# Four graph layers on one core: the second layer's aggregation as a four-pass product, one norm scale for two row tiles, parts in a new order

### Which function is being tuned?

```python
def _L1_gnn_ref(x, A_shape, w, a):
    y = x @ w
    s = y @ a
    A = s[..., :, None] + s[..., None, :]
    A = jnp.tanh(A / 8.0) * 8.0
    A = jnp.where(A >= 0, A, 0.1 * A)
    A = jnp.exp(A) * A_shape
    A = A / jnp.sum(A, axis=-1, keepdims=True)
    A = A * jnp.sum(A_shape, axis=-1, keepdims=True)
    return A @ x @ w
...
h = jnp.maximum(_layernorm(x, axis=-1), 0.0)
x = x + _L1_gnn_ref(h, adj, w, a)
```

### What does the change do?

The second layer's aggregation is made by `aggregate` from `alpha` and a new float32 buffer `value`, which shares its place with other buffers; the parts `a_high1`, `a_low1` and `y_low` are gone, and the column of ones is copied into `value` and `value_high` once a graph by ScalarE. A norm's scale is made for two row tiles at once, in the first layer for all four. ORDER is new throughout: it begins at another point of the period, `load_x` stands right behind `store`, and `ctx:3:2` and the output products stand elsewhere among the second layer's parts.

```diff
 ORDER = """
-    load_adj:0:0 inverse:29:2 exp:30:2 negate:31:2 y:1:1 y:2:1 y_copy:0:1 y_copy:1:1 y:3:1 turn:27:2 y_low:0:1
...
-    p_copy:27:2 out2:0:2 p_copy:28:2 store:0:3 s1_copy:0:1 load_x:0:0 p_copy:29:2 scale:30:2 x_out2:0:2
-    t_tanh:0:1 y_low:2:1 t_tanh:1:1 stats3:0:2 t_tanh:2:1 t_pre:0:1 turn:30:2 scale:31:2 p_copy:30:2 t_pre:1:1
-    stats3:1:2 turn:31:2 p_copy:31:2 t_exp:0:1 y_low:3:1 weight:3:2 var3:0:2 rstd3:0:2 t_exp:1:1 alpha1:0:1
-    t_pre:2:1 t_tanh:3:1 norm3:0:2 t_exp:2:1 t_pre:3:1 var3:1:2 stats0:0:0 var0:0:0 alpha1:1:1 stats0:1:0
-    a_high1:0:1 alpha1:2:1 a_low1:0:1 t_exp:3:1 ctx:3:2 a_high1:1:1 out2:1:2 alpha1:3:1 turn_h3:0:2 a_high1:2:1
-    a_low1:1:1 a_low1:2:1 rstd0:0:0 a_high1:3:1 a_low1:3:1 rstd3:1:2 x_out2:1:2 stats3:2:2 var3:2:2 agg1:0:1
...
+    mask:11:2 store:0:3 load_x:0:0 a_high0:2:1 inverse:6:2 turn:4:2 negate:9:2 x_bias:1:2 g_low:3:1 negate:10:2
...
+    mix1:1:1 exp:12:2 u_high:0:1
+    stats0:0:0 negate:14:2 sum1:2:1 inv1:2:1 p_copy:7:2 inverse:12:2 negate:15:2 exp:13:2 u_low:0:1 turn:9:2
...
+    p_copy:30:2 s1_copy:0:1 p_copy:31:2 x_out2:0:2 t_tanh:0:1 t_tanh:1:1 stats3:0:2 t_pre:0:1 var3:0:2
+    stats3:1:2 weight:3:2 t_tanh:2:1 t_exp:0:1 var3:1:2 t_pre:1:1 ctx:3:2 rstd3:0:2 out2:1:2 alpha1:0:1
+    t_tanh:3:1 norm3:0:2 t_exp:1:1 turn_h3:0:2 norm3:1:2 alpha1:1:1 t_pre:2:1 t_pre:3:1 t_exp:2:1 t_exp:3:1
+    x_out2:1:2 alpha1:2:1 alpha1:3:1 stats3:2:2 stats3:3:2 turn_h3:1:2 var3:2:2 var3:3:2 rstd3:1:2 norm3:2:2
+    agg1:0:1 agg1:1:1 inv2:0:1 scale2:0:1 norm3:3:2 x2:0:1 turn_h3:2:2 inv2:1:1 stats2:0:1 scale2:1:1 var2:0:1
...
 """
...
+def rstd_tiles(layer, i):
+    return slice(0, NT) if layer == 0 else slice(2 * i, 2 * i + 2)
...
+        value = sb_shared("value", [P, NT, D + 2])
         value_high = sb("value_high", [P, NT, D + 2], F32R)
...
                 elif name == "agg1":
-                    aggregate3(part, value_high, value_low, ("y_copy", "a_high1"), ("y_low", "a_low1"))
+                    aggregate(part, alpha, value[:, :, 0:D + 1], ("y_copy", "alpha1"))
...
                     act.wait_ge(done["g_ab"], at("g_ab", i, g))
+                    if i == 0:
+                        if g == 0:
+                            act.wait_ge(s_ones, 1)
+                        act.copy(value_high[:, :, D:D + 2], ones[:, :, :])
...
-                elif name in ("a_high0", "a_high1"):
-                    product = "alpha" + name[-1]
-                    act.wait_ge(done[product], at(product, i, g))
+                elif name == "a_high0":
+                    act.wait_ge(done["alpha0"], at("alpha0", i, g))
                     act.copy(alpha_high[:, i, :], alpha[:, i, :]).then_inc(done[name], 1)
...
                     act.wait_ge(done["y"], at("y", i, g))
+                    if i == 0:
+                        act.copy(value[:, :, D:D + 2], ones[:, :, :])
                     act.mul(s8[:, i:i + 1], bank[b][:, D:D + 1], 0.125)
-                    act.copy(value_high[:, i, 0:D], bank[b][:, 0:D]).then_inc(done["y_copy"], 1)
+                    act.copy(value[:, i, 0:D], bank[b][:, 0:D]).then_inc(done["y_copy"], 1)
...
-                    pool.wait_ge(done[f"var{layer}"], at(f"var{layer}", i, g))
-                    pool.tensor_scalar(var_eps[:, layer, i:i + 1], mean_var[layer][:, i, 1:2], LN_EPS, 0.0, ALU.add, ALU.add)\
-                        .then_inc(s_eps, 1)
+                    mine = rstd_tiles(layer, i)
+                    pool.wait_ge(done[f"var{layer}"], at(f"var{layer}", mine.stop - 1, g))
+                    pool.tensor_scalar(var_eps[:, layer, mine], mean_var[layer][:, mine, 1:2].rearrange("p t o -> p (t o)"),
+                                       LN_EPS, 0.0, ALU.add, ALU.add).then_inc(s_eps, 1)
                     eps += 1
                     pool.wait_ge(s_eps, eps)
-                    pool.tensor_tensor(rstd[layer][:, i:i + 1], var_eps[:, layer, i:i + 1], minus_half[:, :], ALU.pow)\
+                    pool.tensor_tensor(rstd[layer][:, mine], var_eps[:, layer, mine], minus_half[:, mine], ALU.pow)\
                         .then_inc(done[name], 1)
...
-                elif name == "y_low":
-                    b = BANKS_OF["y", i, g][0][0]
-                    dve.wait_ge(done["y_copy"], at("y_copy", i, g))
-                    dve.tensor_tensor(value_low[:, i, :], bank[b][:, 0:D], value_high[:, i, 0:D].bitcast(F32),
-                                      ALU.subtract).then_inc(done["y_low"], 1)
```

More of the change, by code:

```diff
@@ L36 @@
 ORDER = """
-    load_adj:0:0 inverse:29:2 exp:30:2 negate:31:2 y:1:1 y:2:1 y_copy:0:1 y_copy:1:1 y:3:1 turn:27:2 y_low:0:1
-    exp:31:2 y_copy:2:1 inverse:30:2 y_copy:3:1 inverse:31:2 scale:29:2 turn:28:2 s1:0:1 y_low:1:1 turn:29:2
-    p_copy:27:2 out2:0:2 p_copy:28:2 store:0:3 s1_copy:0:1 load_x:0:0 p_copy:29:2 scale:30:2 x_out2:0:2
-    t_tanh:0:1 y_low:2:1 t_tanh:1:1 stats3:0:2 t_tanh:2:1 t_pre:0:1 turn:30:2 scale:31:2 p_copy:30:2 t_pre:1:1
-    stats3:1:2 turn:31:2 p_copy:31:2 t_exp:0:1 y_low:3:1 weight:3:2 var3:0:2 rstd3:0:2 t_exp:1:1 alpha1:0:1
@@ L42 @@
-    t_pre:2:1 t_tanh:3:1 norm3:0:2 t_exp:2:1 t_pre:3:1 var3:1:2 stats0:0:0 var0:0:0 alpha1:1:1 stats0:1:0
-    a_high1:0:1 alpha1:2:1 a_low1:0:1 t_exp:3:1 ctx:3:2 a_high1:1:1 out2:1:2 alpha1:3:1 turn_h3:0:2 a_high1:2:1
-    a_low1:1:1 a_low1:2:1 rstd0:0:0 a_high1:3:1 a_low1:3:1 rstd3:1:2 x_out2:1:2 stats3:2:2 var3:2:2 agg1:0:1
-    stats3:3:2 rstd3:2:2 norm3:1:2 var3:3:2 inv2:0:1 scale2:0:1 agg1:1:1 var0:1:0 rstd3:3:2 turn_h3:1:2
-    norm3:2:2 x2:0:1 norm3:3:2 stats0:2:0 turn_h3:2:2 turn_h3:3:2 stats2:0:1 agg1:2:1 inv2:1:1 high3:0:2
@@ L47 @@
[L47 to L86, removed]
@@ L87 @@
-    p_copy:24:1 negate:29:1 exp:28:1 mask:30:1 weight:2:1 turn:25:1 turn:26:1 deg:3:0 inverse:28:1 scale:27:1
-    exp:29:1 ctx:2:1 p_copy:25:1 negate:30:1 scale:28:1 y:0:0 mask:31:1 p_copy:26:1
+    mask:11:2 store:0:3 load_x:0:0 a_high0:2:1 inverse:6:2 turn:4:2 negate:9:2 x_bias:1:2 g_low:3:1 negate:10:2
+    scale:5:2 a_high0:3:1 a_low0:2:1 a_low0:3:1 scale:6:2 v_out:0:2 p_copy:2:2 p_copy:3:2 score:3:2 exp:7:2
+    exp:8:2 turn:5:2 v_out:1:2 hop1:0:1 deg:3:1 inverse:7:2 dinv:0:2 exp:9:2 inverse:8:2 p_copy:4:2 mask:12:2
@@ new lines @@
+    hop1:1:1 negate:11:2 sum1:0:1 negate:12:2 scale:7:2 inverse:9:2 inv1:0:1 mask:13:2 scale:8:2 scale:9:2
+    mix1:0:1 negate:13:2 exp:10:2 turn:6:2 mask:14:2 exp:11:2 turn:7:2 sum1:1:1 p_copy:5:2 p_copy:6:2
+    inverse:10:2 mask:15:2 hop1:2:1 turn:8:2 inv1:1:1 inverse:11:2 scale:10:2 mix1:1:1 exp:12:2 u_high:0:1
+    stats0:0:0 negate:14:2 sum1:2:1 inv1:2:1 p_copy:7:2 inverse:12:2 negate:15:2 exp:13:2 u_low:0:1 turn:9:2
+    mix1:2:1 scale:11:2 score:4:2 exp:14:2 mask:16:2 u_high:1:1 scale:12:2 mask:17:2 u_low:1:1 inverse:13:2
@@ new lines @@
+    hop1:3:1 turn:10:2 sum1:3:1 p_copy:8:2 p_copy:9:2 u_high:2:1 turn:11:2 inv1:3:1 scale:13:2 inverse:14:2
+    negate:16:2 turn:12:2 weight:0:2 mask:18:2 exp:15:2 mix1:3:1 inverse:15:2 exp:16:2 negate:17:2 negate:18:2
+    mask:19:2 inverse:16:2 p_copy:10:2 scale:14:2 u_high:3:1 var0:0:0 p_copy:11:2 score:5:2 u_low:2:1 turn:13:2
+    u_low:3:1 mask:20:2 p_copy:12:2 ctx:0:2 negate:19:2 exp:17:2 inverse:17:2 stats0:1:0 scale:15:2 mask:21:2
+    stats0:2:0 var0:1:0 scale:16:2 p_copy:13:2 x_bias:2:2 exp:18:2 scale:17:2 inverse:18:2 exp:19:2 negate:20:2
@@ new lines @@
+    turn:14:2 hop2:0:1 mix2:0:1 turn:15:2 negate:21:2 mask:22:2 negate:22:2 mask:23:2 inverse:19:2 exp:20:2
+    inverse:20:2 hop2:1:1 p_copy:14:2 turn:16:2 score:6:2 exp:21:2 p_copy:15:2 x1:0:1 inverse:21:2 turn:17:2
+    stats1:0:1 scale:18:2 scale:19:2 exp:22:2 negate:23:2 mix2:1:1 mask:24:2 mask:25:2 negate:24:2 turn:18:2
+    p_copy:16:2 inverse:22:2 exp:23:2 scale:20:2 hop2:2:1 turn:19:2 x1:1:1 turn:20:2 hop2:3:1 mask:26:2
+    scale:21:2 var1:0:1 inverse:23:2 mix2:2:1 mask:27:2 stats1:1:1 var1:1:1 exp:24:2 x1:2:1 mix2:3:1 p_copy:17:2
@@ new lines @@
+    negate:25:2 negate:26:2 exp:25:2 stats1:2:1 p_copy:18:2 scale:22:2 inverse:24:2 p_copy:19:2 turn:21:2
+    turn:22:2 x_bias:3:2 inverse:25:2 x1:3:1 scale:23:2 var1:2:1 p_copy:20:2 turn:23:2 exp:26:2 rstd1:0:1
+    score:7:2 p_copy:21:2 negate:27:2 exp:27:2 inverse:26:2 stats1:3:1 weight:1:2 p_copy:22:2 var1:3:1 rstd1:1:1
+    norm1:0:1 mask:28:2 negate:28:2 norm1:1:1 scale:24:2 turn_h1:0:1 turn_h1:1:1 norm1:2:1 scale:25:2
+    p_copy:23:2 scale:26:2 ctx:1:2 norm1:3:1 mask:29:2 turn_h1:2:1 negate:29:2 turn:24:2 mask:30:2 turn_h1:3:1
@@ new lines @@
+    exp:28:2 weight:2:2 inverse:27:2 mask:31:2 high1:0:1 inverse:28:2 var0:2:0 low1:0:1 negate:30:2 p_copy:24:2
+    load_adj:0:0 turn:25:2 high1:1:1 exp:29:2 exp:30:2 scale:27:2 turn:26:2 low1:1:1 scale:28:2 negate:31:2
+    y:0:1 ctx:2:2 turn:27:2 y:1:1 y:2:1 exp:31:2 turn:28:2 inverse:29:2 p_copy:25:2 stats0:3:0 inverse:30:2
+    y:3:1 p_copy:26:2 y_copy:0:1 p_copy:27:2 scale:29:2 y_copy:1:1 inverse:31:2 y_copy:2:1 p_copy:28:2 turn:29:2
+    scale:30:2 turn:30:2 y_copy:3:1 scale:31:2 s1:0:1 var0:3:0 turn:31:2 out2:0:2 deg:0:0 p_copy:29:2
@@ new lines @@
```

(42 more changed lines are left out.)

### What did one profiled run look like?

One profiled execution on the slowest core, in us unless ns is written; L12 is line 12 of the kernel. 1 busy time (PEld: TensorE's weight loads), 2 busy tenths in 40 slices (PEclk: granted clock), 3 DMA queues, 4 the chain that ended last, 5 costly groups with the idle time before them and its releaser, 6 DMA issues.

```text
span 1622.5 us, 34761 instructions
## 1 busy us (share of the span) xinstructions
PE 1497.5 (92%) x11932; PEld 1248.7 (77%) x11932; DVE 1225.3 (76%) x3961; ACT 1184.1 (73%) x2771; POOL 732.5 (45%) x1607
## 2 busy tenths in 40 slices
PE   6698998989989898998989989898998989989887
PEld 5577887878878687887878878787887878878765
DVE  6677787877778677786877778687786877778663
ACT  4379495986949679495976949679494976949673
POOL 0146363453635436363453636435363453636352
PEclk9799999999999999999999999999999999999999
DMA  5001001010100101001010100101001010100000
GB/s 175 1 1 40 1 2 53 1 53 1 34 20 2 53 1 53 1 2 53 2 54 1 40 14 2 53 1 53 1 2 53 1 54 1 40 27 2 1 14 14
DMA packets 29885, 39.71 MB, mean 24 GB/s; under 512 B 1936, under 2 KB 21008, under 8 KB 29712
## 3 DMA queue, kind: packets, MB, share of 16 engines
q1 hardware_dynamic: 29712, 37.49, 7.4%
HBM read 29.10 MB, written 8.39 MB: 23 GB/s over the span
## 4 chain that ended last, share of the span: by engine, by line
PE 71%; DVE 8%; DMA 7%; ACT 7%; issue 2%; POOL 2%; SPq 0%; POOLq 0%; DVEq 0%; ACTq 0%
PE bank L402 22%; PE bank L527 11%; PE bank L520 7%; PE bank L422 7%; PE bank L434 5%; PE bank L441 5%; PE bank L440 5%; DMA out_dram<-x 5%; PE bank L538 4%; PE bank L461 3%; DMA x<-in_x_dram 3%; PE bank L481 2%; ACT probs_t L696 2%; ACT scores L684 2%; DVE alpha_low L843 2%
## 5 line engine op out<-in xcount | busy, mean ns | idle before, releaser
L755 POOL TENSOR_SCALAR scores<-scores,inverse 128x512 f32<-128x512 f32 x512 | 368.4, 724 | 166.2 <-DVE inverse L923 165.6
L684 ACT ACTIVATE scores<-scores,minus_peak 128x512 f32<-128x512 f32 x512 | 376.4, 746 | 22.6 <-POOL minus_peak L750 20.8
L918 DVE CUSTOM_DVE_ANT_0 scores<-bank,adj 128x512 f32<-128x512 f32 x512 | 339.4, 682 | 66.4 <-PE bank L520 63.4
L527 PE MATMUL bank<-ident,scores 128*128 128x128 f32 x2048 | 292.7, 277 | 16.0 <-DVE value_low L853 11.2
L696 ACT COPY probs_t<-bank 128x512 f32<-128x512 f32 x512 | 293.4, 598 | 7.4 <-PE bank L527 7.4
L527 PEld LDWEIGHTS bank<-ident,scores 128*128 128x128 f32 x2048 | 226.7, 140 | 85.6 <-issue 48.0
L750 POOL TENSOR_SCALAR minus_peak<-peak 128x1 f32<-128x1 f32 x512 | 114.9, 227 | 365.8 <-DVE peak L918 358.8
L736 POOL TENSOR_SCALAR var_eps<-mean_var 128x1 f32<-128x1 f32 x256 | 67.6, 264 | 315.1 <-DVE mean_var L798 310.2
L402 PE MATMUL bank<-wg,ht 128*128 128x258 f32 (+1 forms) x768 | 160.1, 352 | 3.6 <-DVE wg L967 3.6
L740 POOL TENSOR_TENSOR rstd<-var_eps,minus_half 128x1 f32<-128x1 f32 x256 | 151.3, 591 | 21.3
L600 ACT ACTIVATE ht<-bank 128x512 fp32r<-128x512 f32 x128 | 69.5, 595 | 119.1 <-PE bank L461 119.0
(11 more groups left out here) (124 smaller groups left out, 3274.3 us busy)
## 6 DMA issues: line engine op xcount, KB each, us to landing
adj<-in_adj_dram SPq DMA_DIRECT2D x16, 1024.0 KB, 6.0
x<-in_x_dram SPq DMA_DIRECT2D x16, 512.0 KB, 4.0
out_dram<-x SPq DMA_DIRECT2D x16, 512.0 KB, 6.9
probs_t<-in_L_gnn_Wk_dram SPq DMA_DIRECT2D x1, 768.0 KB, 5.9
probs_t<-in_L_gnn_Wv_dram SPq DMA_DIRECT2D x2, 256.0 KB, 7.0
probs_t<-in_L_gnn_W_dram SPq DMA_DIRECT2D x1, 512.0 KB, 7.7
probs_t<-in_L_gnn_bk_dram SPq DMA_DIRECT2D x1, 384.0 KB, 7.5
probs_t<-in_L_gnn_aw_dram SPq DMA_DIRECT2D x1, 256.0 KB, 6.3
```

The lines of the kernel that those rows point to most:

```text
L527: last = pe.transpose(to[:, c * P:(c + 1) * P], scores[:, i % RING, c * P:(c + 1) * P], ident[:, :])
L684: act.activation(scores[:, s, :], scores[:, s, :], ACT.Exp, bias=minus_peak[:, s:s + 1], accum_out=sums[:, s:s + 1]).then_inc(done["exp"], 1)
L755: pool.tensor_scalar(scores[:, s, :], scores[:, s, :], inverse[:, s:s + 1], 0.0, ALU.mult, ALU.add)\
L918: dve.tensor_tensor_reduce(scores[:, s, :], bank[b][:, :], adj[par][:, r, :], MASK_SCALE, LOWEST, ALU.mult, ALU.max, peak[:, s:s + 1]).the ...
```

### What were the times without the change?

| | before |
|---|---|
| median of 3 runs | 1623.25 us (1622.59 to 1623.36) |
| profiled execution | 1624.32 us, span 1622.5 us |
| PE busy | 1497.5 us, 92% |
| PE weight loads busy | 1248.7 us, 77% |
| DVE busy | 1225.3 us, 76% |
| ACT busy | 1184.1 us, 73% |
| POOL busy | 732.5 us, 45% |
| mean granted TensorE clock | 0.974 |

### Did it help?

Change in run time: -4.0%.

The changed kernel takes 1558.64 us (median of 4 runs, 1556.33 to 1559.29) against 1623.30 us before: a ratio of 0.960, 95% interval 0.958 to 0.962, or 64.7 us less. The forecast was 1604 us with a range from 1582 to 1632.

What follows compares the result with a forecast made beforehand. TensorE was taken to bound the kernel; 1.0 for added passes, -2.5 for idle time, +0.3 for a copy gave about -1.2 us a graph, 19 us over 16 graphs: 1604 us, between 1582 and 1632.

Steps and rivals of the forecast that it cites:

- TensorE bounds the kernel: Whole period: TensorE is busy 92.7 us of 97.3 us, so it was taken to set the time.
- one stretch of the period: The 32 us with one graph's attention end and the next's second-layer aggregation; nearly all TensorE idle time, 4.9 us, lies there.
- the four-pass product: Second layer's aggregation on TensorE: 257 columns in four-pass form add about 1.0 us a graph, 16 us in all.
- half the idle time of the stretch: TensorE in the 32 us stretch: of 4.9 us idle, half expected to go, 2.5 us a graph.
- a little of the time at the lower clock: TensorE in the same stretch, granted clock 0.95: a little of this time also goes, with no size of its own.
- moving the context copy: ScalarE: the copy moves ahead of about half the tanh, Prelu and exp work; the first output product had waited 2.58 us.
- the late x load: It landed at 646.1 us, mid-stretch, with VectorE's statistics behind it; now it comes long before them; no separate size.
- a shared norm scale: Norm's chain: one scale for two tiles shortens it; no size given.
- ScalarE's small copies of the ones: ScalarE: a second small copy adds 0.3 us a graph to the net.
- The way to slower: TensorE waits as long, now for the last exp, and pays its added passes in full: 1640 us; slower given 0.25.

### Why was the forecast right in its direction and wrong in its size?

The main cause of the 64.7 us: TensorE, which sets the period, lost most of its waits where one graph's attention ends and the next one's second layer aggregates. On the mean of fourteen periods its idle time fell from 5.0 to 1.4 us, and the period from 97.1 to 92.8 us. This took the new order and the product without a split together. In the old order the product took only 13.6 us off (1609.05 us); in the new order with the split put back, the kernel was 0.3% faster than before instead of 4.0% (1618.40 us, with the splits at one choice of places). The context copy ahead of the exponentials lets TensorE finish the attention early; it can then use the time only if alpha can be multiplied as soon as it is made.

A path from the old kernel to the new one puts sizes to it: product, and store ahead of the adjacency load, 11 us; the context copy and the last probabilities moved ahead of most exponentials, 21 us; the rest of the new order, 15 us; one norm scale for several row tiles, 18 us. The sizes hold for this path alone, since the parts depend on each other. What in the rest of the order makes its 15 us was not taken apart; about 5 of them lie at the start and in the last graph, not in the periods.

Point by point:

- That TensorE bounds the kernel, and that its losses lie in one stretch of the period: right. The period fell by 4.2 us, and its idle time by 3.6.
- That the four-pass product adds about 1.0 us of TensorE's work a graph: right within 0.3 us. A period without a fall of the clock has 90.4 us of busy time with the split (old kernel, store and x load moved), 91.2 us with the product changed as well, and 91.4 us in the changed kernel. The Trainium skill, "FP8 and Floating Point Precision", section TensorE Precision Notes, gives a true FP32 product four passes through the array; the trace agrees, since 257 columns four times at 2.4 GHz are by estimate 0.428 us, and a product took 0.435.
- That half the idle time of the stretch, 2.5 us, would go, with a little of the time at the lower clock: this step failed. The half rested on no row, and the slow work had no term in the sum. Of 5.0 us of idle time a period 3.6 went. TensorE's busy time fell too, from 92.08 to 91.45 us on the mean of fourteen periods, though the product had added 1.0; so 1.6 us of slow work went as well. The net was 1.0 - 3.6 - 1.6 = -4.2 us a period, where -1.2 had been forecast. The lower clock is only a part of the 1.6: in two of the fourteen old periods it did not fall, and TensorE was still busy 91.0 and 91.2 us. Those two were only 0.4 us shorter than the others (96.7 against 97.2 us), as TensorE then was idle 5.6 us. So of the 4.2 us the end of the falls alone explains, by an estimate from these, under 0.4 us; the rest went with the waits.
- That moving the context copy would shorten its wait: right. The output product's wait for it fell from 2.58 to 1.01 us. Before, the copy stood behind not most but all of the tanh, Prelu and exp work, and with the product and the store already changed the move of the copy and of the last probabilities took TensorE's waits from 4.6 to 2.5 us a period.
- That the late x load held the stretch up: true of the old kernel, where store and x load moved alone took 18.6 us off. Beside the product the same move took nothing more off (1612.39 against 1609.05 us), since TensorE's waits for ScalarE, 4.6 us in a period without a fall, were the same with the move and without it. Both removals were named as gains; they lay on one path, and the second one gained nothing there.
- That a shared norm scale shortens the norm's chain: it was given no price, and was worth 17.9 us against single scales at the same places. Its larger effect lies elsewhere than was said: with single scales in the new order GpSimd makes four of them within 4.4 us in the midst of the attention, and TensorE waits 0.84 us for the probabilities behind them, of the 1.3 us that a period is longer.
- 0.3 us was charged for ScalarE's small copies of the ones; 0.24 us was measured for one, on an engine that had just lost four copies of 0.6 us. It did not belong in TensorE's sum.
- The way to slower, TensorE waiting as long for the last exponential instead: it did not come about. TensorE's wait for alpha, which is made from it, is 0.2 to 0.4 us.

### What carries over to other kernels?

Where the bounding engine loses time in one stretch, set the ceiling by the period less the engine's work at full pace, here 97.1 - 90.4 = 6.7 us, and not by its idle time alone, since slow work among the waits can go with them. Gains of several moves in one stretch are not a sum: one move shows nothing while another wait ends as late, and a reordering may pay only together with the edit that takes the work behind it away. Look in every in-order queue, that of the DMA issues too, for an entry that waits long ahead of entries that are ready.

### What did the runs show of the hardware that was not expected?

The granted clock fell with no idle gap of TensorE longer than 2.6 us before it. In the old order with the product changed and the store moved, some periods fell and some did not, with the same waits of 2.2 us twice. What a fall costs depends on what follows. The third number is the period's length, the fourth TensorE's busy time:

```profile
458.26:554.15 95.89, 91.18 (x731) 76.40 (x729) 71.83 (x237) 71.52 (x170) 45.42 (x101) 1.00 0.07 23
554.15:651.71 97.56, 92.84 (x731) 77.57 (x729) 71.74 (x237) 71.52 (x170) 45.38 (x101) 0.98 0.07 23
651.71:747.68 95.97, 92.88 (x730) 77.00 (x729) 71.81 (x237) 71.58 (x170) 45.40 (x101) 0.98 0.07 23
```

The second period pays 1.7 us for its fall; the third has the same extra busy time and pays nothing, since the fall ended in a wait: TensorE waited 0.58 us for the context copy in it, not 2.20. Nor did the longest gap decide: with the split put back into the new order the clock fell in all fourteen periods, in the one shown after five gaps of 0.68 to 1.18 us within 8 us; with the context copy moved in the old order it fell in none, with gaps of 1.43, 0.51 and 0.43 us in the one looked at. In the changed kernel it fell in none of the fourteen.

On GpSimd the power for a norm's scale took 561 ns for one column, about 710 for two and about 1040 for four: two tiles together cost 710 ns, apart 1122.
